# Adding expert rows and Mamba's rows to the output by accumulating transfers, instead of a final pass over the tokens

## The chip, the core and the metric

One core of one Trainium2 chip. The metric is the device time of the kernel in microseconds; three runs of the kernel before gave 1460.31 us as the median (1458.16 to 1464.03). PE is the matrix engine (TensorE), PEld its weight loads, DVE is VectorE, ACT is ScalarE, POOL is GpSimd, SP only issues transfers.

## What is computed

A block of a language model on x of 2 x 2048 tokens with 256 features, everything in float32:

```python
xn = layernorm(x)
out = x + mamba(xn) + ffn(xn)
# mamba: x@W_in -> conv(4 taps) -> silu -> delta, B, C -> scan over the tokens, 512 channels x 16 states
#        y = (scan + u*D) * silu(res);  y @ W_out
# ffn:   softmax over 15 experts, the best 3 of each token, their weights made to sum to 1
#        sum over the 3 of weight * (gelu(g)*h*mult @ fc2 + b2)   + one shared expert of double width
```

## The kernel before, in words

**Stages.** The tokens are cut into NC = 8 chunks of 512 (four blocks of 128 rows). A front part (to about 120 us) makes the layer norm, the gate logits and the routing: for each of the 3 x 4096 pairs of token and expert a slot number (`slot`) and a weight (`wk`), with the slots of an expert padded to whole tiles of 256 rows, at most 62 tiles. Then one loop of 256 steps runs on all engines at once, 32 steps to a chunk. Step q on DVE makes two products (`drive`, L1145) and two scans of 512 tokens (`scan`, L1156); POOL multiplies the states by C (`read_out`, L1089) and keeps the last state (`keep`, L1079); PE sums the products in PSUM (`state_sum`, L693); ACT makes the decays (`decay`, L885), three steps ahead. `read_out(q)` waits for the drive of step q+1, and `scan(q)` for `read_out(q-3)`.

**What is hung on the steps.** The order of the rest is written out by hand, by step number s and by r = s % 32. Steps 8 to 55 spread the tokens: POOL (`spread`, L1056) copies slot and row numbers into place for 24 units and issues 96 indirect DMAs, which write rows of normalized x into `x_slots`; a row is 256 features and the number of the output row. Steps 2 to 65 make the shared expert, eight steps to a chunk; its result plus x is built in `xa[:, 0]` (`add_shared`) and stored by SP in the DRAM array `partial_sums` (L374). From step 69 on an expert tile i starts every three steps (`tile_at`, FIRST = 69, PERIOD = 3): SP loads weights and slot rows, PE turns the rows (`turn_rows`, step -1) and projects (`expert_gate` 0, `expert_up` +2, `expert_out` +4), ACT copies and applies gelu (`copy_rowsT` 0, `gelu` +1, `copy_out` +5), DVE multiplies (`expert_product` +3) and makes the numbers of the output rows (`output_rows`, +1, padding rows get a trash row), POOL scatters (`scatter`, L1091, +6 and +7, 128 rows of 1 KB each) into `expert_outputs`, an array with a row for each pair of token and expert. The scatters wait only for the tile's result, and `copy_out` for the scatters of two tiles back.

**Mamba's rows.** At r = 4 to 7 of the next chunk PE projects Mamba's result of a chunk into the bank `po` (with the experts' second bias, weighted, in the same sum). DVE adds it to `xa[:, 1]`, which holds the chunk's partial sums (`add_out`, L1204, r = 5 and 7), and SP stores it again (L472, r = 10) and loads the next one (L476, r = 20). `po` is shared by many jobs in the fixed order `side`.

**The final pass.** When the loop has ended and all scatters have landed, ACT loads for each chunk the three expert rows of every token (L1038), SP loads the partial sums, DVE makes 12 multiply-adds of 128 x 256 (L1452), SP stores the chunk to `out` (L491).

## Time and profile before

| | |
|---|---|
| median of three runs | 1460.31 us |
| the profiled execution | 1466.89 us, span of its instructions 1465.1 us |
| mean granted PE clock in it | 0.927 of full speed |
| busy: DVE / PE / POOL / ACT | 90% / 79% / 65% / 64% |
| moved by DMA | 310.52 MB |

The span runs from the first to the last instruction or transfer of one profiled execution; the profiled execution's own time is 1.8 us more. Instruction rows give the start, the duration, engine and line, what is written from what, and in square brackets how long the engine had been idle and what released it. The time to landing of a DMA is from its issue to the moment its semaphore is complete. A line number is that of the kernel before.

### The profile page before, as it was taken

To read this page: it belongs to the slowest core of one execution; us is meant where nothing else is said; L and a number is where in the kernel's file an instruction comes from. 1 tells how busy PE (TensorE), PEld (TensorE's weight loads), DVE (VectorE), ACT (ScalarE), POOL (GpSimd) and SP (SyncE) were. 2 spreads that over 40 slices of the span, in tenths; PEclk is the share of its full clock that TensorE was granted. 3 is DMA by queue.
4 is the path that set the end of the run, shared out by engine and by line. 5 is a ranking of instruction groups with operands and counts; after the bars stand their busy time and mean duration, and the time that the engine had idled before them with its cause. 6 is when DMAs were issued, how large, how long until landed. Compare 5 with 4: busy or idle time off the path is not lost.

```text
span 1465.1 us, 19596 instructions
## 1 busy us (share of the span) xinstructions
PE 1161.9 (79%) x5708; PEld 864.6 (59%) x5708; DVE 1314.4 (90%) x1773; ACT 941.9 (64%) x1454; POOL 947.6 (65%) x742
## 2 busy tenths in 40 slices
PE   2755879789888797989888988898979898978710
PEld 1322546456555576767766767677767676867610
DVE  6278988998979999899999998999999999999756
ACT  1234455544546477987888788878888888779400
POOL 3003589988887557776677767777777677677700
PEclk9776999999999899999999999999999998999965
DMA  9971246574554456766676667666766666677498
GB/s 349 421 252 49 97 149 200 175 240 157 187 187 155 164 192 186 254 205 196 222 248 207 207 216 241 198 221 191 246 221 201 209 221 224 205 241 231 140 290 283
DMA packets 125640, 310.52 MB, mean 212 GB/s; under 512 B 14096, under 2 KB 59296, under 8 KB 125408
## 3 DMA queue, kind: packets, MB, share of 16 engines
q1 hardware_dynamic: 98848, 248.35, 51.8%
q0 software_dynamic: 13152, 45.22, 7.9%
q10 hardware_dynamic: 13536, 15.73, 3.1%
q8 instruction: 46, 0.75, 0.2%
q14 instruction: 58, 0.48, 0.1%
HBM read 243.59 MB, written 65.65 MB: 211 GB/s over the span
## 4 chain that ended last, share of the span: by engine, by line
PE 26%; DVE 23%; issue 19%; POOL 18%; ACT 9%; DMA 5%; DVEq 1%; POOLq 0%; SPq 0%; ACTq 0%
POOL scanbuf L1089 12%; DVE scanbuf L1156 7%; DVE y L1145 6%; PE y L693 4%; PE fh L563 4%; PE fh L652 4%; POOL slot_inputs L1073 4%; ACT scanbuf L885 2%; PE po L596 2%; PE po L634 2%; DMA xn_rows<-region 2%; ACT L806 2%; DVE region L1166 2%; PE fh L674 1%; DVE moebuf L1234 1%
## 5 line engine op out<-in xcount | busy, mean ns | idle before, releaser
L1089 POOL TENSOR_TENSOR scanbuf<-scanbuf,spreadbuf 128x1024 f32<-128x1024 f32 x256 | 602.6, 2354 | 278.0 <-DVE y L1145 267.2
L1156 DVE TENSOR_TENSOR_SCAN scanbuf<-scanbuf,state,y 128x512 f32<-128x512 f32 x384 | 468.4, 1258 | 0.0
L885 ACT ACTIVATE scanbuf<-region,am 128x512 f32<-128x512 f32 x512 | 340.0, 715 | 186.3 <-DVE scanbuf L1156 132.2
L1145 DVE TENSOR_TENSOR y<-region,spreadbuf 128x512 f32<-128x512 f32 x512 | 355.6, 737 | 0.0
L693 PE MATMUL y<-ident,scanbuf 128*128 128x128 f32 x2048 | 280.5, 282 | 90.4 <-POOL scanbuf L1089 90.0
L693 PEld LDWEIGHTS y<-ident,scanbuf 128*128 128x128 f32 x2048 | 240.3, 145 | 141.8 <-POOL scanbuf L1089 124.6
L652 PE MATMUL fh<-moebuf,wp 128*128 128x256 f32 x992 | 249.7, 396 | 31.5 <-ACT moebuf L891 29.7
L652 PEld LDWEIGHTS fh<-moebuf,wp 128*128 128x128 f32 x992 | 188.9, 197 | 82.8 <-ACT moebuf L891 41.1
L1095 POOL DMA_INDIRECT expert_outputs<-moebuf,iy x124 | 157.8, 1273 | 23.7 <-issue 17.6
L1156 DVE TENSOR_TENSOR_SCAN scanbuf<-scanbuf,y 128x512 f32<-128x512 f32 x128 | 148.4, 1198 | 0.3 <-ACT scanbuf L885 0.3
L1073 POOL DMA_INDIRECT slot_inputs<-moebuf,ix x96 | 108.0, 1125 | 25.3 <-issue 18.3
L1079 POOL COPY state<-scanbuf 128x2 f32<-128x2 f32 x192 | 56.0, 291 | 100.5 <-DVE scanbuf L1156 99.9
L674 PE MATMUL fh<-wp,moebuf 128*128 128x256 f32 x496 | 119.3, 384 | 0.0
L806 ACT ACT_TABLE_LOAD x87 | 111.6, 1283 | 1.6
L674 PEld LDWEIGHTS fh<-wp,moebuf 128*128 128x128 f32 x496 | 92.1, 193 | 20.2 <-issue 9.7
L563 PE MATMUL fh<-xnTs,wp 128*128 128x512 f32 x192 | 88.2, 599 | 6.8 <-ACT act L919 6.8
L1166 DVE SCALAR_TENSOR_TENSOR region<-xr,cw,region 128x512 f32<-128x512 f32 x96 | 75.2, 824 | 19.8 <-ACT region L818 19.8
L905 ACT ACT_TABLE_LOAD x62 | 79.5, 1283 | 1.1
L596 PE MATMUL po<-win,xnT 128*128 128x256 f32 x256 | 65.3, 400 | 14.9 <-ACT sresT L831 14.6
L585 PE MATMUL po<-xnT,win 128*128 128x512 f32 x128 | 64.6, 629 | 15.4 <-ACT region L818 9.9
L571 PE MATMUL fh<-wp,act 128*128 128x256 f32 x256 | 70.6, 425 | 0.0
L634 PE MATMUL po<-wout,gatedbuf 128*128 128x256 f32 x256 | 65.6, 400 | 0.0
(136 smaller groups left out, 1442.6 us busy)
## 6 DMA issues: line engine op xcount, KB each, us to landing
spreadbuf<-bc_rows SPq DMA_DIRECT2D x256, 512.0 KB, 4.9
wp<-in_packs SPq DMA_DIRECT2D x62, 514.0 KB, 5.3
moebuf<-slot_inputs SPq DMA_DIRECT2D x62, 257.0 KB, 5.4
wp<-in_packs SPq DMA_DIRECT2D x62, 257.0 KB, 4.9
slot_inputs<-gatedbuf POOLq DMA_DIRECT2D x17, 899.5 KB, 28.5
region<-expert_outputs ACTq DMA_DIRECT2D x24, 512.0 KB, 6.4
partial_sums<-xa SPq DMA_DIRECT2D x16, 512.0 KB, 6.0
xa<-partial_sums SPq DMA_DIRECT2D x16, 512.0 KB, 5.0
```

The lines of the kernel that those rows point to most:

```text
L563: mm = pe.matmul(bank[:, :], w1[f // NF][:, m, ft * P:(ft + 1) * P], src[:, m, :], start=(m == 0), stop=(m == KM - 1))
L652: mm = pe.matmul(fh[bank][:, f * ST:(f + 1) * ST], w1[i % 2][:, m, ft * P:(ft + 1) * P], xsT[i % 2][:, m, :], start=(m == 0), stop=(m == K ...
L674: mm = pe.matmul(fh[0][:, t * DM:(t + 1) * DM], eact[i % 2][:, f, t * P:(t + 1) * P], w2[i % 2][:, f, :], start=(f == 0), stop=(f == NF - 1))
L693: mm = pe.matmul(yT[q % 2][:, t * P:(t + 1) * P], hC[q % 3][:, i, t * P:(t + 1) * P], ident[:, :], is_transpose=True, start=False, stop=False,
L806: sa.preload_act_table_set("natural_log_exp_and_others")
L885: e = sa.activation(dA[q % DAR][:, i, :], delta[:, d, :], ACT.Exp, scale=am[:, at:at + 1])
L1073: gp.indirect_dma_start(x_slots[:, :], bass.IndirectOffsetOnAxis(ix[j][:, k * NT + t:k * NT + t + 1], 0), stage[j][:, t, :], None).then_in ...
L1089: gp.tensor_tensor(hC[q % 3], h[q % 3], Cb[k % 2], ALU.mult).then_inc(s_hC, 1)
L1095: gp.indirect_dma_start(y_rows[:, :], bass.IndirectOffsetOnAxis(iy[i % 4][:, t:t + 1], 0), ys[i % 2][:, t, :], None).then_inc(s_mys[i % 2] ...
L1145: dv.tensor_tensor(dBu[i][:, :], du[:, d, :], Bb[k % 2][:, i, :], ALU.mult).then_inc(s_dBu, 1)
L1156: dv.tensor_tensor_scan(h[q % 3][:, i, :], dA[q % DAR][:, i, :], dBu[i][:, :], 0.0 if first else state[:, at:at + 1], ALU.mult, ALU.add).t ...
L1166: dv.scalar_tensor_tensor(out=U[c % 2][:, j, :], in0=xr[:, j, k:k + TC], scalar=cw[:, j, k:k + 1], in1=U[c % 2][:, j, :], op0=ALU.mult, op ...
```

## The change

What it does: a slot row gets a second extra element, the pair's weight, and padding rows carry a row number outside the output. `copy_out` on ACT scales each row by its weight, taken from the slot rows by a new small copy (`take_row_weights`). `scatter` adds the rows directly to `out` by an accumulating indirect DMA, in which numbers out of bounds are skipped. Waits keep two accumulations from working on the same rows at once: the first scatter of a tile waits for the scatters of the tile before, and for Mamba's accumulations issued before it. The shared expert's sum goes to `out` by a plain store. Mamba's bank is copied by ACT (`take_out`) into `xa[:, 1]`, and POOL adds that to `out` by an accumulating DMA of 512 KB (`add_mamba_rows`), at steps 41, 74, 107, 137, 170, 203 and 233 and once at the end, after the scatters issued before it have landed. `add_out`, the stores and loads of partial sums at r = 10 and r = 20 and the whole final pass are gone. Core of the diff:

```diff
-    ROW = DM + 1
+    ROW = DM + 2
+    RN, RW = DM, DM + 1
+    NOWHERE = float(2 * B * L)
...
             def store_shared(c):
                 sp.wait_ge(s_oc, 2 * c + 2)
-                sp.dma_start(partc[c], xa[:, 0, :, :]).then_inc(s_xst, 16)
+                sp.dma_start(outc[c], xa[:, 0, :, :]).then_inc(s_xst, 16)
...
                 at_least(sp, s_iy, i - 1)
+                at_least(sp, s_ow, i - 1)
                 sp.dma_start(xs[i % 2][:, :, :], xsl[i]).then_inc(s_mx[i % 2], 16)
...
-                if r == 10 and c > 0:
-                    sp.wait_ge(s_sv, after("out", c - 1, 1))
-                    sp.dma_start(partc[c - 1], xa[:, 1, :, :]).then_inc(s_pst, 16)
-                elif r == 20:
-                    sp.wait_ge(s_xst, (c + 1) * 16)
-                    at_least(sp, s_pst, c * 16)
-                    sp.dma_start(xa[:, 1, :, :], partc[c]).then_inc(s_xa[1], 16)
-                    if c + 2 < NC:
-                        load_xnT(c + 2)
+                if r == 20 and c + 2 < NC:
+                    load_xnT(c + 2)
...
             def copy_out(i):
                 sa.wait_ge(s_m2, i + 1)
                 at_least(sa, s_mys[i % 2], i // 2 * NST * 16)
-                sa.activation(ys[i % 2][:, :, :], fh[0][:, :].rearrange("p (t d) -> p t d", d=DM), ACT.Copy)\
-                    .then_inc(s_my, 1)
+                sa.wait_ge(s_ow, i + 1)
+                for t in range(NST):
+                    e = sa.activation(ys[i % 2][:, t, :], fh[0][:, t * DM:(t + 1) * DM], ACT.Copy,
+                                      scale=ow[i % 4][:, t:t + 1])
+                e.then_inc(s_my, 1)
+
+            def take_row_weights(i):
+                sa.wait_ge(s_mx[i % 2], (i // 2 + 1) * 16)
+                at_least(sa, s_my, i - 3)
+                sa.activation(ow[i % 4][:, :], xs[i % 2][:, :, RW], ACT.Copy).then_inc(s_ow, 1)
+
+            def take_out(c, half):
+                sa.wait_ge(s_sf, after("out", c, half))
+                at_least(sa, s_pst, c * 16)
+                sa.activation(xa[:, 1, 2 * half:2 * half + 2, :], po[:, :].rearrange("p (t d) -> p t d", d=DM),
+                              ACT.Copy).then_inc(s_sv, 1)
...
+                    gp.tensor_copy(stage[j][:, :, RW], wk[:, lo:lo + NT]).then_inc(s_row, 1)
+                    gp.wait_ge(s_row, 3 * unit + 3)
...
             def scatter(i, t):
                 if t == 0:
                     gp.wait_ge(s_my, i + 1)
                     gp.wait_ge(s_iy, i + 1)
-                gp.indirect_dma_start(y_rows[:, :], bass.IndirectOffsetOnAxis(iy[i % 4][:, t:t + 1], 0),
-                                      ys[i % 2][:, t, :], None).then_inc(s_mys[i % 2], 16)
+                    gp.wait_ge(s_xst, NC * 16)
+                    at_least(gp, s_mys[(i + 1) % 2], (i + 1) // 2 * NST * 16)
+                    at_least(gp, s_pst, mamba_rows_added(FIRST + PERIOD * i + 6) * 16)
+                gp.indirect_dma_start(out_rows, bass.IndirectOffsetOnAxis(iy[i % 4][:, t:t + 1], 0),
+                                      ys[i % 2][:, t, :], None, bounds_check=B * L - 1, oob_is_err=False,
+                                      compute_op=ALU.add).then_inc(s_mys[i % 2], 16)
+
+            def mamba_rows_at(q):
+                c, r = q // 32 - 1, q % 32
+                if c < 0 or r not in (9, 10, 11) or (q - FIRST) % PERIOD != 2:
+                    return None
+                return c
...
+            def add_mamba_rows(c, tiles_scattered):
+                gp.wait_ge(s_sv, after("out", c, 1))
+                gp.wait_ge(s_xst, (c + 1) * 16)
+                for i in range(2):
+                    at_least(gp, s_mys[i], (tiles_scattered + 1 - i) // 2 * NST * 16)
+                gp.dma_start(outc[c], xa[:, 1, :, :], accum_op=ALU.add).then_inc(s_pst, 16)
...
-            def add_out(c, half):
-                dv.wait_ge(s_sf, after("out", c, half))
-                dv.wait_ge(s_xa[1], (c + 1) * 16)
-                rows = xa[:, 1, 2 * half:2 * half + 2, :]
-                dv.tensor_tensor(rows, rows, po[:, :].rearrange("p (t d) -> p t d", d=DM), ALU.add).then_inc(s_sv, 1)
...
-                dv.tensor_tensor(iy[i % 4][:, :], xs[i % 2][:, :, DM], trash[i % 2], ALU.max).then_inc(s_iy, 1)
+                dv.tensor_copy(iy[i % 4][:, :], xs[i % 2][:, :, RN]).then_inc(s_iy, 1)
...
+            tok_of = rows_of[:, 0:NC * TOPK * NT].rearrange("p (c k t) -> p k c t", k=TOPK, t=NT)
+            for k in range(TOPK):
+                fr.done(dv.tensor_scalar(tok_of[:, k], tok_of[:, k], float(-2 * ST - k * B * L), None, ALU.add))
```

Removed with it, not shown: the final pass on SP (L481 to L507), on ACT (L1031 to L1039) and on DVE (L1444 to L1458).

## Rows read from the trace of the kernel before

**Rows 1.** The page, busy time of the engines over the whole span.
```profile
PE 1161.9 (79%) x5708; PEld 864.6 (59%) x5708; DVE 1314.4 (90%) x1773; ACT 941.9 (64%) x1454; POOL 947.6 (65%) x742
```

**Rows 2.** Windows by stage: us, busy us of each engine, PE clock, DMA share, GB/s.
```profile
175.00:457.00 282.00, 239.01 (x1005) 153.66 (x1004) 256.20 (x277) 141.66 (x208) 243.93 (x238) 0.96 0.54 180
...
540.00:1379.00 839.00, 737.09 (x3967) 594.50 (x3965) 819.51 (x1082) 692.52 (x1077) 610.60 (x420) 0.97 0.66 217
...
1401.00:1465.10 64.10, 0.00 (x0) 0.00 (x0) 39.57 (x95) 0.00 (x0) 0.00 (x0) 0.51 0.88 291
```

**Rows 3.** Chain of waits from 175 to 457 us, share of each line.
```profile
by line: POOL scanbuf L1089 26.2%; POOL slot_inputs L1073 19.2%; PE fh L563 13.8%; issue 13.0%; PE y L693 4.7%; PE po L585 3.1%; POOL state L1079 2.2%; POOL moebuf L1070 2.1%; PE fh L571 2.1%; DVE y L1145 1.8%; POOL ix L1069 1.7%; ACT scanb
```

**Rows 4.** Timeline of the end (start, us, engine, line): POOL, then DVE.
```profile
1383.04 0.96 POOL L1095 DMA_INDIRECT expert_outputs<-moebuf,iy  x1 [0.30 <-issue]
...
1399.85 0.69 DVE L1208 TENSOR_TENSOR xa<-xa,po 128x512 f32<-128x512 f32 x1 [5.26 <-PE po L634]
```

**Rows 5.** Groups of instructions by line: busy us, mean ns, idle before.
```profile
L913 ACT ACTIVATE moebuf<-fh 128x512 f32<-128x512 f32 x62 | 36.2, 583 | 19.5 <-PE fh L674 19.5
...
L1213 DVE TENSOR_TENSOR iy<-moebuf,rows_of 128x2 uint32<-128x2 f32 x62 | 16.2, 262 | 0.0
...
L1208 DVE TENSOR_TENSOR xa<-xa,po 128x512 f32<-128x512 f32 x16 | 10.9, 681 | 19.4 <-PE po L634 19.3
L1070 POOL COPY moebuf<-rows_of 128x4 f32<-128x4 f32 x24 | 10.8, 451 | 0.0
...
L1054 POOL DMA_DIRECT2D slot_inputs<-gatedbuf x18 | 9.9, 558 | 13.7 <-DMA region<-in_x 13.7
```

**Rows 6.** DMA issues, KB, us to landing: from 540 to 1379, then from 1400 us.
```profile
xa<-partial_sums SPq DMA_DIRECT2D x7, 512.0 KB, 6.1
partial_sums<-xa SPq DMA_DIRECT2D x6, 512.0 KB, 6.7
...
xa<-partial_sums SPq DMA_DIRECT2D x7, 512.0 KB, 4.4
partial_sums<-xa SPq DMA_DIRECT2D x1, 512.0 KB, 4.7
```

**Rows 7.** Scatters (L1095): all, ns and starts; their landings; landings from 1379 us.
```profile
L1095 POOL DMA_INDIRECT expert_outputs<-moebuf,iy x124: 956/1271/1459, 552.0 to 1388.4; - x124
...
DMA to landing us min/median/max: 2.4/5.6/7.7
...
DMA to landing us min/median/max: 2.4/2.4/3.7
```

**Rows 8.** Waits from 540 to 1379 us (last row: whole span): us, times, longest.
```profile
PEld fh L652 <- ACT moebuf L891: 41.1, 33, 3.2
...
DVE moebuf L1234 <- PE fh L652: 10.6, 6, 3.3
...
DVE xa L1208 <- PE po L634: 2.7, 4, 1.1
...
DVE wp L1275 <- DMA wp<-in_packs: 7.4, 1, 7.4
```

**Rows 9.** Timeline of POOL around step 203, from 1146 to 1160 us.
```profile
1146.79 1.27 POOL L1095 DMA_INDIRECT expert_outputs<-moebuf,iy  x1 [0.16 <-issue]
...
1149.21 2.34 POOL L1089 TENSOR_TENSOR scanbuf<-scanbuf,spreadbuf 128x1024 f32<-128x1024 f32 x1 [0.72 <-DVE y L1145]
...
1154.88 2.35 POOL L1089 TENSOR_TENSOR scanbuf<-scanbuf,spreadbuf 128x1024 f32<-128x1024 f32 x1 [3.20 <-DVE y L1145]
1157.38 1.43 POOL L1095 DMA_INDIRECT expert_outputs<-moebuf,iy  x1 [0.15 <-issue]
...
1159.93 2.35 POOL L1089 TENSOR_TENSOR scanbuf<-scanbuf,spreadbuf 128x1024 f32<-128x1024 f32 x1 [0.72 <-DVE y L1145]
```

**Rows 10.** Timeline of ACT and of PE, same stretch.
```profile
1158.88 0.90 ACT L897 ACTIVATE wp<-wp 128x256 f32<-128x256 f32 x2
...
1167.55 3.78 PE L652 MATMUL fh<-moebuf,wp 128*128 128x256 f32 x8 [2.94 <-ACT moebuf L891]
```

101 lines of the change are left out of this document (24 added, 77 removed).

## The prediction

> **What bounds the kernel now.** I read the busy times first [rows 1]: VectorE (DVE) works 90% of the span, so the mean says DVE. The mean hides four stages, so the windows come next [rows 2]. From 175 to 457 us, where tokens are spread into the slots, DVE is busy 91% and POOL 86%; the chain of waits of that stage [rows 3] lies 51% on POOL's lines, with part of its 13% "issue" between them, and a good 20% on PE. From 540 to 1379 us, the expert tiles beside Mamba's scan, DVE is busy 819.5 of 839 us (98%), PE 88%, ACT 83% and POOL 73%: DVE is the bound there. From 1379 to 1401 us the last tile and the last output projection drain. From 1401 to 1465.1 us only DVE and the DMA queues work: this is the final pass.
>
> **The final pass goes (a gain).** Before, DVE makes Mamba's last sum at 1399.85 + 0.69 = 1400.5 us [rows 4]; after that come 8 chunks of loads, 12 multiply-adds each and a store, to 1465.1. That is 64.6 us. What takes its place: ACT copies the bank instead of DVE adding it (0.58 us for a copy of that size [rows 5], against 0.69: nothing), then POOL issues one accumulating transfer of 512 KB and waits for it. Nothing in the trace accumulates. Its lower bound is the plain store of the same bytes at that moment, 4.7 us [rows 6]; its upper bound is that plus a load of the same bytes, 4.4 us, so 9.1. I take 7.0, in the middle, since reads and writes can overlap but the sum can't start before the old row is there. With 0.5 us for POOL's issue (one issued there takes 0.56 [rows 5]): **64.6 - 7.5 = 57.1 us gained**. The last scatters don't delay it: the last tile but one has its second one out at 1383.04 [rows 4]; landing 7 us later it would let the last tile's two out at 1390 and 1391.4, and these land by 1398.5 at the price of the scatters below, ahead of the copy at 1400.5.
>
> **Spreading (a loss).** Each of 24 units gets a third small copy on POOL, the weight into the row, like the copy of the row number: 0.451 us [rows 5], 24 x 0.451 = 10.8 us. Bounds: nothing where POOL waits anyway, 10.8 where it is the chain. With POOL's share of the chain at about 60% (51% and its issue gaps) I take 6.5. The first of Mamba's eight accumulations (after step 41) is issued in this stage and nobody waits for it soon: 0.5 us for its issue. Together **+7**. The three additions to the row numbers at the start of DVE are on 32 columns (about 0.2 us each) and lie before DVE's wait of 7.4 us for the shared weights [rows 8]; if that wait weren't there they would cost 0.6.
>
> **DVE in the tile stage (a gain).** Two additions per chunk leave DVE, 12 of the 16 between 457 and 1379 us, at 0.681 us [rows 5]: 8.2 us, and 2.7 us of DVE's waits for the projection [rows 8] go with them. DVE has no other slack (98%), so most of the 10.9 counts; ACT and PE hold some back: **-9**. What is late next on DVE is the product of an expert tile, which waits 10.6 us in all for PE already [rows 8].
>
> **ACT (a small loss).** The copy of a tile's result becomes two with a scale: the nearest row is the pair of scaled copies of the same width, 0.90 us from first to last [rows 10], against 0.583 [rows 5], so +0.32 x 62 = 20 us. PE's turning of the next tile's rows waits for this copy, and ACT's copy of those rows is what PE's first projection waits for 33 times in 62 [rows 8]. So it counts for half the tiles, and there only in part, because DVE sets the pace: I take +5, bounds 0 and 20. The 62 copies of two weights per row (DVE's of the same shape takes 0.26 us [rows 5]) stand behind that copy in ACT's queue and ahead of nothing urgent: the decay is made three steps ahead, and ACT has 17% of the stage idle [rows 2]. ACT's take-over of the 14 bank copies (0.6 us and a wait for PE of some 0.2 to 1 us) has the same cover; without it these two would cost about 15 + 14 us. SP loses 16 transfers and gets one more wait (for the weights taken two tiles back), past long before. **+5**.
>
> **The scatters' new wait.** The first scatter of a tile now waits until the two of the tile before have landed. Behind it on POOL stands the read-out (L1089) of the next step; for it wait PE and, two steps later, the scan. The distance from a tile's second scatter to the next tile's first is 10.6 us in one place (1146.79 to 1157.38 [rows 9]); on average a tile takes (1388.4 - 1.3 - 552.0) / 61 = 13.7 us (1.3 is the last pair's own distance), less some 4.2 between its own two scatters, so 9.5 [rows 7]. A plain scatter lands 5.6 us after its issue (2.4 to 7.7) [rows 7]. For the accumulating one: not under 5.6, and not over twice that, 11.2, if the row is first read in a trip as long as the write. Without load, in the drain, a scatter lands in 2.4 us [rows 7]; so 3.2 of the 5.6 are queueing, and one more trip adds about 1.5: I take 7.1, nearest to the plain scatter. That is under 9.5: **nothing**. Single ones that land late are covered by POOL's slack of 3.1 us per tile (three read-outs of 2.35, two scatters of 1.27 [rows 7, 9] and about 1.0 of state copies and gaps make 10.6 of 13.7). If the descriptors take POOL longer than 1.27 us, the same slack covers 1.5 us per scatter. Padding rows are now left out instead of going to the trash rows, which can only help.
>
> **Mamba's accumulations (a loss).** Seven are issued inside the loop; for six a scatter waits in the next step. Take the one after step 203 [rows 9]: its second scatter was issued at 1146.79 and would land at 1153.9, while POOL is free at 1151.56: 2.3 us of waiting. The transfer goes out at 1153.9; the next read-out (1154.88) isn't hurt. A plain store of 512 KB lands in 6.7 us under load, a load in 6.1 [rows 6]: bounds 6.7 and 12.8; I take 9.0, so it lands at 1162.9. The scatter due at 1157.38 waits 5.5 us, and the read-out due at 1159.93 is 5.5 late, and with it everything on PE. PE idles 2.9 us there before its next projection [rows 10], and POOL has its slack of about 3 us in the next tile; about 1.5 us should reach DVE. Six of these: **+9** (bounds 0 at 6.7 us, 40 at 12.8).
>
> **Sum.** -57.1 + 7 + 0 - 9 + 5 + 0 + 9 = -45 us. The durations are those of the profiled execution, 1466.9 us outside and 1465.1 inside, 6.6 above the median of the runs shown; the terms don't change with that, so 1460.3 - 45 = 1415.5, and I forecast **1416**.
>
> **Rivals.**
> *A. The 512 KB accumulations land late* (12.8 us, read and write one after the other). For: the old rows must be there before the sums can be written. Against: rows follow one another, so that one's read can go beside another's write, and DMA is only 66% busy [rows 2]. The scatter is then 9.3 us late, 6.5 of it reaches DVE, six times: 39 in place of 9, and 2 at the end: 1448. Chance 0.10.
> *B. ACT and POOL become the chain*: the longer copies count in full (20 in place of 5), the spreading too (11 in place of 6.5), and DVE's gain is lost to waits for PE by a third: 1416 + 15 + 4 + 3 = 1438. For: PE waits for ACT in half the tiles. Against: DVE at 98%. Chance 0.14.
> *C. Slower: the scatters form a chain.* A tile can't be shorter than one landing plus the 4.1 us that a scatter, the state's copy and a read-out take between its own two scatters. With the upper bound of 11.2 us it takes 15.3 in place of 13.7: 1.6 x 61 = 98 us, all on POOL and behind it DVE, at every tile: 1416 + 98 = 1514. It decides from a landing of 9.6 us; the gain is eaten at 9.6 + 45/61 = 10.3. Against: the longest plain landing is 7.7. Chance 0.12.
> That an accumulation in the DMA path reads two sources, and that both reads go down the same ring, so that such a transfer runs at half the rate of a copy, is what the Trainium skill says (Collectives: The Full Stack, section The bandwidth ceiling: the fold count and why AG ≠ RS ≠ AR). By that rule A and C are the forecast as far as a landing is moving of bytes; the trace has no accumulating transfer and can't say, but a landing of 2.4 us without load against 5.6 with load says that a scatter is mostly waiting, not bytes.
> *D. All is covered*: no stall, no loss on ACT, none in spreading: 1416 - 21 = 1395. It lies at the end of the forecast's own case.
>
> **How the numbers follow.** The forecast's case (1398 to 1432) has 0.64, A 0.10, B 0.14, C 0.12. The range 1398 to 1450 takes in the forecast, B and A, and leaves out C and D. This kernel's measurement can tell about 0.5% (7 us) from no change. Faster by more than that is the forecast, B and most of A: 0.84; the rest of A and the near side of C: 0.04; slower: 0.12.
>
> **What would show it.** Right: the span ends 7 to 9 us after ACT's last bank copy; scatters land in 6 to 9 us; POOL idles before its first scatter of a tile only in some six places, by 4 to 7 us; DVE stays at 97% or more in the tile stage, which gets shorter by a few us; the spreading stage is 5 to 10 us longer. Wrong: a tile period that equals a landing plus 4 us (C), gaps of 9 us and more on POOL six times (A), more of PE's waits for ACT's copies (B). A scatter landing above 10 us would make the forecast wrong in sign.

## The result, and the profile after

Four executions of the changed kernel took 1438.70 to 1442.11 us, median 1441.27, and four of the kernel before, in turn with them, 1458.16 to 1468.90, median 1462.17. The ratio is 0.985 (95% interval 0.9809 to 0.9891): faster by 22 us, give or take 6, which is 1.5% and clear of the noise. The forecast was a gain of 45, so the sign is right, the time lies within the range given, and half of the gain is missing. The profiled execution took 1442.11 us outside and spans 1440.2. Its busy times, against [rows 1]:

```profile
PE 1166.6 (81%) x5708; PEld 867.7 (60%) x5708; DVE 1314.9 (91%) x1664; ACT 969.7 (67%) x1594; POOL 1037.1 (72%) x775
```

PE is the same. ACT has 28 us more (the scaled halves, the copies of the weights and those of the bank), POOL 90 us more, of which some 75 in the tile stage. DVE has lost 109 instructions and is not a microsecond less busy. The windows of the three stages, against [rows 2] (stretch, its length, then busy us and instructions of PE, PEld, DVE, ACT, POOL, the granted clock of TensorE, DMA share, GB/s):

```profile
175.00:457.00 282.00, 237.38 (x989) 152.44 (x987) 259.37 (x272) 139.97 (x206) 249.65 (x258) 0.96 0.55 175
540.00:1407.50 867.50, 744.04 (x3967) 599.61 (x3965) 855.08 (x1072) 717.11 (x1208) 684.93 (x426) 0.96 0.71 202
1407.50:1440.20 32.70, 17.21 (x72) 12.66 (x72) 3.35 (x6) 3.12 (x6) 11.98 (x7) 0.81 0.13 17
```

The tile stage now lasts until 1407.5, where the last scan starts; before, that was 1377.7. So 29.8 us are lost ahead of the end, and about 55 are gained behind it. **The end** went as forecast. The timeline of all engines from 1429 us (start, us, engine, line; in brackets the idle time before and what ended it), and the last accumulation's landing:

```profile
1429.56 0.60 ACT L878 ACTIVATE xa<-po 128x512 f32<-128x512 f32 x1 [5.26 <-PE po L585]
1430.45 1.37 POOL L1084 DMA_DIRECT2D out<-xa  x1 [9.46 <-ACT xa L878]
...
DMA to landing us min/median/max: 5.9/5.9/5.9
```

ACT's last copy ends at 1430.16, POOL issues at 1430.45, the transfer lands 5.9 us later at 1436.35, and the span ends at 1440.2. From the last sum to the end it is 10.0 us in place of 64.6: 54.6 gained.

**The tile stage** is where the time went. All scatters (L1064), then all 512 KB accumulations (L1084): counts and ns, what their engine waited for, who waited for them, landings; against [rows 7] and [rows 6]:

```profile
L1064 POOL DMA_INDIRECT out<-moebuf,iy x124: 1551/1850/3278, 555.2 to 1419.4; - x124
...
DMA to landing us min/median/max: 2.7/6.1/9.2
```
```profile
L1084 POOL DMA_DIRECT2D out<-xa x8: 1367/1373/1433, 375.4 to 1430.4; - x8
its engine sat idle before it (us, times) until:
  DMA out<-moebuf,iy: 10.8, 5
  ACT xa L878: 9.5, 1
who waited for it (us, times):
  POOL out L1064: 18.7, 3
...
DMA to landing us min/median/max: 5.9/8.5/10.6
```

A scatter lands in 6.1 us, but it keeps POOL for 1.85 us where it was 1.27. A 512 KB accumulation lands in 8.5 us, up to 10.6, and keeps POOL for 1.37. The place that the forecast worked out, step 203, against [rows 9] (POOL's timeline; L1084 is the accumulation):

```profile
1162.40 1.85 POOL L1064 DMA_INDIRECT out<-moebuf,iy  x1 [0.15 <-issue]
...
1164.82 2.35 POOL L1053 TENSOR_TENSOR scanbuf<-scanbuf,spreadbuf 128x1024 f32<-128x1024 f32 x1
1169.20 1.37 POOL L1084 DMA_DIRECT2D out<-xa  x1 [2.04 <-DMA out<-moebuf,iy]
...
1170.50 2.57 POOL L1053 TENSOR_TENSOR scanbuf<-scanbuf,spreadbuf 128x1024 f32<-128x1024 f32 x1
1180.15 1.92 POOL L1064 DMA_INDIRECT out<-moebuf,iy  x1 [7.08 <-DVE y L1137]
...
1181.56 3.02 POOL L1053 TENSOR_TENSOR scanbuf<-scanbuf,spreadbuf 128x1024 f32<-128x1024 f32 x1
```

The accumulation waits 2.04 us for its own tile's scatters (forecast 2.3), lands 10.1 us after its issue, and the next tile's first scatter stands 7.08 us (forecast 5.5; the profile names DVE's product of 1174.35 as releaser, but the scatter goes out 0.9 us after the landing at 1179.3, and DVE had long been done). From the read-out of that step (1164.82) to the second one after it (1181.56) it is 16.7 us, and was 10.7 [rows 9].

**How DVE loses time without waiting.** DVE's idle time in the stage fell, from 19.3 to 12.3 us. Its busy time grew from 818.2 (until 1377.7) to 855.1 us, although ten additions of 0.68 us had gone from this stretch. The groups of its instructions in the tile stage, kernel before, then after (shapes, busy us, mean ns, idle before):

```profile
L1156 DVE TENSOR_TENSOR_SCAN scanbuf<-scanbuf,state,y 128x512 f32<-128x512 f32 x298 | 363.5, 1258 | 0.0
L1145 DVE TENSOR_TENSOR y<-region,spreadbuf 128x512 f32<-128x512 f32 x362 | 240.1, 706 | 0.0
...
L1166 DVE SCALAR_TENSOR_TENSOR region<-xr,cw,region 128x512 f32<-128x512 f32 x60 | 43.1, 756 | 0.0
```
```profile
L1148 DVE TENSOR_TENSOR_SCAN scanbuf<-scanbuf,state,y 128x512 f32<-128x512 f32 x300 | 365.8, 1258 | 2.8 <-POOL scanbuf L1053 2.8
L1137 DVE TENSOR_TENSOR y<-region,spreadbuf 128x512 f32<-128x512 f32 x362 | 260.2, 761 | 0.0
...
L1158 DVE SCALAR_TENSOR_TENSOR region<-xr,cw,region 128x512 f32<-128x512 f32 x60 | 52.3, 911 | 0.0
...
L1220 DVE SCALAR_TENSOR_TENSOR moebuf<-fh,wp,moebuf 128x256 f32<-128x256 f32 x120 | 50.8, 462 | 4.9 <-PE fh L603 4.9
L1199 DVE CAST iy<-moebuf 128x2 uint32<-128x2 f32 x60 | 25.1, 419 | 0.0
```

A scan takes 1258 ns in both. A product of two arrays in SBUF (L1145, now L1137) went from 706 to 761 ns, 362 times; a convolution tap (L1166, now L1158) from 756 to 911, 60 times; the cast of the scatters' row numbers takes 419 ns on average, with a median of 273. The products' median is 686 ns, as if nothing had happened: it is single instructions that are long. The timeline of DVE, then of POOL, at the second tile behind the last in-loop accumulation:

```profile
1330.36 3.90 DVE L1199 CAST iy<-moebuf 128x2 uint32<-128x2 f32 x1
1334.18 1.29 DVE L1137 TENSOR_TENSOR y<-region,spreadbuf 128x512 f32<-128x512 f32 x2
1335.38 2.44 DVE L1148 TENSOR_TENSOR_SCAN scanbuf<-scanbuf,state,y 128x512 f32<-128x512 f32 x2
1337.75 3.75 DVE L1137 TENSOR_TENSOR y<-region,spreadbuf 128x512 f32<-128x512 f32 x2
```
```profile
1329.00 5.23 POOL L1053 TENSOR_TENSOR scanbuf<-scanbuf,spreadbuf 128x1024 f32<-128x1024 f32 x2
1336.38 1.57 POOL L1064 DMA_INDIRECT out<-moebuf,iy  x1 [2.15 <-DVE y L1137]
1337.39 2.93 POOL L1053 TENSOR_TENSOR scanbuf<-scanbuf,spreadbuf 128x1024 f32<-128x1024 f32 x1
```

The pair of products at 1337.75 takes 3.75 us, where the one at 1334.18 takes 1.29. What differs is POOL: its read-out (L1053) runs from 1337.39 to 1340.3, beside the long pair; and DVE's cast of 3.90 us ends at 1334.26, when a pair of read-outs ends (1334.23). In the kernel before, a read-out waits for the products of the next step (the wait on `s_dBu` ahead of it serves only this order) and so begins as DVE begins the two scans, 2.44 us, and ends with them, 2.35 us later. A read-out that comes late reaches past the scans into DVE's next instructions, and they are held until it is through. Counted over the tile stage, with each instruction of DVE other than a scan taken against the median of its line, and called beside a read-out if the two overlap by 0.3 us or more: 63 stood beside a read-out before and lost 8.5 us; 136 do now and lose 53.1. All others lose 2.1 and 0.7. Together that is 43.3 us more; less the 6.8 of the ten additions that went it is 36.5 of the 36.9 by which DVE's busy time grew.

Not every instruction of DVE is held. Of the 136, 65 have all their inputs in SBUF, and they lose 53.4 us; the other 71 (the product of an expert tile, L1220, and Mamba's gate, L1193) have one input in a PSUM bank, and they lose nothing (-0.3 us). The scans belong to the second kind, since the products that they read lie in PSUM banks (`dBu`), and they keep their 1258 ns. That fits the place of a read-out beside scans. The split is read from the kernel and the trace; no run here moves an operand from one memory to the other. Why the read-outs are late the experiments tell.

### The profile page after: what moved, and what is told of

Same layout as the page of the kernel before. It is cut to its first block and busy times, and to the rows that moved or that the text cites. A ratio compares the mean times of both kernels' runs of the same rounds, so it can differ in the third digit from the quotient of the medians.

```text
span 1440.2 us, 19584 instructions
## 1 busy us (share of the span) xinstructions
PE 1166.6 (81%) x5708; PEld 867.7 (60%) x5708; DVE 1314.9 (91%) x1664; ACT 969.7 (67%) x1594; POOL 1037.1 (72%) x775
## 5 line engine op out<-in xcount | busy, mean ns | idle before, releaser
L1053 POOL TENSOR_TENSOR scanbuf<-scanbuf,spreadbuf 128x1024 f32<-128x1024 f32 x256 | 645.7, 2527 | 175.0 <-DVE y L1137 165.3
L1148 DVE TENSOR_TENSOR_SCAN scanbuf<-scanbuf,state,y 128x512 f32<-128x512 f32 x384 | 468.3, 1258 | 2.8 <-POOL scanbuf L1053 2.8
L644 PE MATMUL y<-ident,scanbuf 128*128 128x128 f32 x2048 | 285.8, 285 | 122.2 <-POOL scanbuf L1053 122.0
L1137 DVE TENSOR_TENSOR y<-region,spreadbuf 128x512 f32<-128x512 f32 x512 | 377.1, 779 | 0.0
L1064 POOL DMA_INDIRECT out<-moebuf,iy x124 | 227.2, 1832 | 60.4 <-DMA out<-xa 18.7
L1043 POOL COPY state<-scanbuf 128x2 f32<-128x2 f32 x192 | 115.7, 603 | 99.1 <-DVE scanbuf L1148 98.9
L1037 POOL DMA_INDIRECT slot_inputs<-moebuf,ix x96 | 108.5, 1130 | 25.7 <-issue 18.7
L1158 DVE SCALAR_TENSOR_TENSOR region<-xr,cw,region 128x512 f32<-128x512 f32 x96 | 86.5, 941 | 18.8 <-ACT region L769 18.8
L536 PE MATMUL po<-xnT,win 128*128 128x512 f32 x128 | 64.6, 629 | 15.7 <-ACT region L769 11.0
L856 ACT ACTIVATE moebuf<-fh,wp 128x256 f32<-128x256 f32 x124 | 52.1, 471 | 22.5 <-PE fh L603 21.8
```

Of the source, the lines that this page charges most:

```text
L644: mm = pe.matmul(yT[q % 2][:, t * P:(t + 1) * P], hC[q % 3][:, i, t * P:(t + 1) * P], ident[:, :], is_transpose=True, start=False, stop=False,
L856: e = sa.activation(eact[i % 2][:, f, :], fh[1][:, f * ST:(f + 1) * ST], ACT.Gelu, bias=wp[i % 2][:, B1 + NF + f:B1 + NF + f + 1])
L1037: gp.indirect_dma_start(x_slots[:, :], bass.IndirectOffsetOnAxis(ix[j][:, k * NT + t:k * NT + t + 1], 0), stage[j][:, t, :], None).then_in ...
L1043: gp.tensor_copy(state[:, at:at + NS], h[q % 3][:, :, TC - 1]).then_inc(s_st, 1)
L1053: gp.tensor_tensor(hC[q % 3], h[q % 3], Cb[k % 2], ALU.mult).then_inc(s_hC, 1)
L1064: gp.indirect_dma_start(out_rows, bass.IndirectOffsetOnAxis(iy[i % 4][:, t:t + 1], 0), ys[i % 2][:, t, :], None, bounds_check=B * L - 1, o ...
```

## The experiments

All ratios are to the kernel before, which ran between them on the same chip (its medians were 1461.6, 1465.6, 1463.6 and 1462.1 us in the four sets). Between two ratios there is an uncertainty of some 6 us, so the start of the last scan in each profiled execution is given beside them. A profiled execution can stand off its median too: that of e2 took 1426.6 us, 8.3 above, and that of e10 1434.3, 4.1 below. "In-loop accumulations" are the seven ahead of the last one.

| kernel | median us | ratio (95%) | last scan at |
|---|---|---|---|
| before | 1462.2 | 1 | 1377.7 |
| after | 1441.3 | 0.985 (0.9809 to 0.9891) | 1407.5 |
| e1, in-loop accumulations left out | 1415.4 | 0.968 (0.9653 to 0.9707) | 1385.3 |
| e2, no scatter waits for them | 1418.3 | 0.9701 (0.9678 to 0.9723) | 1392.3 |
| e4, plain stores, with the waits | 1428.5 | 0.9777 (0.9757 to 0.9798) | 1400.8 |
| e5, plain scatters | 1432.2 | 0.9805 (0.9784 to 0.9827) | 1396.8 |
| e6, tile behind each one step later | 1427.1 | 0.9722 (0.968 to 0.9763) | 1394.4 |
| e7, SP waits for the last | 1439.7 | 0.9829 (0.9785 to 0.9873) | 1404.5 |
| e8, e7 and the last in halves | 1437.2 | 0.9822 (0.9789 to 0.9855) | 1405.0 |
| e10, one copy per unit | 1438.4 | 0.9837 (0.981 to 0.9864) | 1399.7 |
| e11, e1 with plain scatters | 1405.1 | 0.9581 (0.9544 to 0.9618) | 1372.4 |
| e12, e1 with one unscaled copy | 1413.2 | 0.9634 (0.959 to 0.9679) | 1379.4 |
| e14, e1 with DVE copying the bank | 1422.1 | 0.9728 (0.9695 to 0.976) | 1388.1 |
| e13, e11 with a fill behind scatters | 1411.0 | 0.9633 (0.9584 to 0.9683) | 1379.7 |
| e15, e11 without the order wait | 1634.2 | 1.1156 (1.1099 to 1.1213) | 1604.4 |
| e16, e1, scatters one step later | 1418.6 | 0.9706 (0.9649 to 0.9763) | 1381.6 |
| e9, e6 + e8 + e10 | 1416.8 | 0.9682 (0.9656 to 0.9708) | 1387.3 |
| e17, e9, scatters one step later | 1422.7 | 0.9718 (0.967 to 0.9767) | 1385.6 |

**First set: the in-loop accumulations and the scatters.** The theory is the forecast's, with the Mamba term too small; the rivals are the traffic of the transfers, and the scatters.

e1 leaves out the seven accumulations and both kinds of wait for them; POOL only marks that xa is free:

```diff
-                    add_mamba_rows(mamba_rows_at(q), max(0, (q - FIRST - 7) // PERIOD + 1))
+                    gp.wait_ge(s_sv, after("out", mamba_rows_at(q), 1))
+                    gp.sem_inc(s_left, 1)
...
-                    at_least(gp, s_pst, mamba_rows_added(FIRST + PERIOD * i + 6) * 16)
```

> The seven accumulations of Mamba's rows inside the loop are left out, and with them the waits for them and before them; the rest stands (so Mamba's rows of chunks 0 to 6 are missing in the output). Theory W (the waits around these transfers cost the loop its 30 us): the jumps of 4 to 9 us behind steps 107, 137, 170, 203 and 233 vanish, the loop's last scan starts at about 1378 us instead of 1406, the time is 1411 to 1417 us. Rival P (POOL is too full: accumulating scatters take 1.85 us instead of 1.27, all over the loop): the loop stays at 1395 or more, the time is over 1430. A mixture would lie between and be told apart by the steps.

Measured 1415.4 us, ratio 0.968: the seven cost 0.985 - 0.968 = 0.017 of 1462, 25 us. They were forecast at 9 and half a microsecond of issue. The last scan was expected at about 1378 and came at 1385.3, 22.2 us sooner than in the changed kernel, so some 8 us of the loop's 29.8 have another cause. Most of what is left of the 25 lies at the very end: with POOL waiting for the last landing as before, the span ends 1.4 us after it, where it was 3.8. Why that stretch is shorter stays open.

e2 keeps them but lets them add to an array of their own, so that the next scatter has nothing to wait for:

```diff
-                    at_least(gp, s_pst, mamba_rows_added(FIRST + PERIOD * i + 6) * 16)
...
-                gp.dma_start(outc[c], xa[:, 1, :, :], accum_op=ALU.add).then_inc(s_pst, 16)
+                to = outc[c] if c == NC - 1 else aside[c].rearrange("p (t d) -> p t d", d=DM)
+                gp.dma_start(to, xa[:, 1, :, :], accum_op=ALU.add).then_inc(s_pst, 16)
```

> The seven accumulations go to an array of their own (chunks 0 to 6 of Mamba's rows are missing in the output), so the next tile's scatter need not wait for them; the wait for the scatters before each of them is kept. Theory W, with the landing of 512 KB as the main part: 5 to 7 us of POOL's waiting go away six times, and some 20 of the 30 us come back, 1416 to 1424 us. Rival I (the price is the issue and the wait before it): nearly nothing comes back, 1435 or more. Rival P: nothing comes back either.

1418.3 us: 22 of the 25 us come back without the next scatter's wait, and some 3 (not apart from nothing by the runs) are left for the accumulation's issue and traffic. The array of its own has runs of 4 KB where out has rows of 1 KB, so this part is not quite the same. Its rows (L1085; the last line is of all eight, and the seven alone have a median of 8.3) against after's 1373 ns:

```profile
L1085 POOL DMA_DIRECT2D mamba_rows_aside<-xa x7: 927/930/991, 378.1 to 1303.9; - x7
L1085 POOL DMA_DIRECT2D out<-xa x1: 1368/1368/1368, 1415.4 to 1415.4; - x1
...
DMA to landing us min/median/max: 5.2/7.2/9.3
```

e4 makes all eight plain stores to such an array and keeps the waits:

```diff
-                gp.dma_start(outc[c], xa[:, 1, :, :], accum_op=ALU.add).then_inc(s_pst, 16)
+                gp.dma_start(aside[c].rearrange("p (t d) -> p t d", d=DM), xa[:, 1, :, :]).then_inc(s_pst, 16)
```

> All eight transfers of Mamba's rows are plain stores of 512 KB to an array of their own, issued by POOL at the same places behind the same waits, and waited for by the scatters (Mamba's rows are missing in the output). This measures the add itself. If the add costs a read in a row with the write: landings fall from about 10 to about 7 us, 3 us less waiting at six places, of which a half reaches the time, and 1 to 2 us less at the end: 1428 to 1434 us. If the landing is the software queue's and not the add's: landings of 9 to 10 us and the time of the changed kernel, 1439 to 1443.

The plain store keeps POOL for 0.6 us and lands in 6.4:

```profile
L1085 POOL DMA_DIRECT2D mamba_rows_aside<-xa x8: 600/615/615, 378.6 to 1423.2; - x8
...
DMA to landing us min/median/max: 3.0/6.4/7.7
```

1428.5 us, 0.985 - 0.9777 = 0.0073, 11 us under the changed kernel. About 3 of them are the last one's landing, 3.1 us against 5.9. The other 8 are what the adding and the rows of 1 KB cost in the loop, together: the seven in-loop transfers land in 8.7 us on average in the changed kernel, in 7.4 in e2 (adding, runs of 4 KB) and in 5.9 here (plain, runs of 4 KB). The remaining 17 of the 25 (15.5 by the last scans) would be there with such plain stores too: they come of the rule that no scatter may pass the transfer.

e5 scatters plainly to an array of its own, as before the change, with all waits kept:

```diff
-                gp.indirect_dma_start(out_rows, bass.IndirectOffsetOnAxis(iy[i % 4][:, t:t + 1], 0),
+                gp.indirect_dma_start(y_rows[:, :], bass.IndirectOffsetOnAxis(iy[i % 4][:, t:t + 1], 0),
...
-                                      compute_op=ALU.add).then_inc(s_mys[i % 2], 16)
```

> The scatters write plainly into an array of their own, with all waits and the skipped padding rows kept (the experts' rows are missing in the output). Theory W: away from the accumulations a step takes what it took, because DVE sets the pace there; POOL's issues fall from 1.85 back to 1.3 us, so it catches up sooner after each long wait: 5 to 10 us, 1431 to 1436 us. Rival P: the POOL time of 124 x 0.57 = 71 us comes back for the greater part, 1420 or less.

1432.2 us, 0.9805: 6.6 us less than the changed kernel, at the edge of what runs can tell; the last scans come 10.7 us sooner. POOL's 72 us of longer issue (124 x 0.58) were forecast as covered.

**Second set.** e6 is the whole computation; the tile behind each in-loop accumulation scatters one step later, so that the landing has a step more:

```diff
+            late = [i for i in range(SLOT_TILES) if mamba_rows_at(FIRST + PERIOD * i + 5) is not None]
...
-                if tile_at(q, 6) is not None:
+                if tile_at(q, 6) is not None and tile_at(q, 6) not in late:
...
-                    scatter(tile_at(q, 7), 1)
+                    scatter(tile_at(q, 7), 0 if tile_at(q, 7) in late else 1)
+                elif tile_at(q, 8) is not None and tile_at(q, 8) in late:
+                    scatter(tile_at(q, 8), 1)
```

> Everything is computed. Behind each accumulation of Mamba's rows in the loop the next tile's two scatters go out one step later (+7 and +8 instead of +6 and +7), so the 512 KB have two steps, 9 to 10 us, to land instead of one. If the wait for that landing is what costs (leaving it out gave 1418.3 us, against 1441.3): POOL waits at most 1 to 2 us there, the following tile's scatter waits 1 to 2 us for the late one, and the time is 1418 to 1427 us. If the delay of a tile's scatters costs as much as the wait (the next tile's scatter follows the late one by one step only and waits for it): 1434 or more.

1427.1 us, ratio 0.9722: 14 to 19 us of the 22 come back (by medians, by ratios). POOL's timeline around step 203 again:

```profile
1160.32 1.37 POOL L1084 DMA_DIRECT2D out<-xa  x1 [0.39 <-issue]
...
1163.26 2.34 POOL L1053 TENSOR_TENSOR scanbuf<-scanbuf,spreadbuf 128x1024 f32<-128x1024 f32 x1
...
1168.30 2.34 POOL L1053 TENSOR_TENSOR scanbuf<-scanbuf,spreadbuf 128x1024 f32<-128x1024 f32 x1 [2.57 <-DVE y L1140]
1172.20 1.84 POOL L1064 DMA_INDIRECT out<-moebuf,iy  x1 [1.55 <-DMA out<-xa]
```

A read-out (1168.30) goes by while the transfer is under way, and the scatter stands 1.55 us in place of 7.08.

e7 has SP wait for the last landing at the program's end, and not POOL:

```diff
-            gp.wait_ge(s_pst, NC * 16)
+            sp.wait_ge(s_pst, NC * 16)
```

> Everything is computed. SP waits for the last accumulation instead of POOL, so that POOL's closing drain (3.3 us in the trace of the changed kernel, after the landing) can run beside the landing of the last 512 KB. If the drain only waits for POOL's own pipeline: the end comes 3 us sooner, 1438 us. If the drain waits for POOL's outstanding transfers: no change, 1441 us.

By the trace the last issue is at 1427.04 and lands 6.0 later, and the span ends at 1435.0: 2.0 us after the landing, where it was 3.8. But the same stretch is 1.4 us in e1 and 4.7 in e5, in both of which POOL waits itself, so the 1.8 us are not shown to come of the change; and the runs (0.9829 against 0.985) can't tell them from nothing.

e11 is e1 with the plain scatters of e5 (the diffs of both), so that nothing else moves:

> The seven accumulations in the loop are left out as before (1415.4 us), and the scatters write plainly into an array of their own besides (Mamba's rows of chunks 0 to 6 and all expert rows are missing in the output). This asks what the accumulating scatter costs where nothing else waits. If it is hidden behind DVE, as forecast: 1413 to 1416 us. If its longer issue (1.83 against 1.28 us) reaches the time by a tenth to a fifth of 124 x 0.55 us: 1402 to 1409 us.

0.968 - 0.9581 = 0.0099, 14.5 us, and the last scans 13.0 sooner. This is the price of the accumulating scatters alone. It isn't the wait between tiles: in e1 no read-out, scatter or accumulation in the tile stage waited for a scatter's landing. What is longer is the issue, 1845 ns in e1, and here:

```profile
L1065 POOL DMA_INDIRECT expert_outputs<-moebuf,iy x124: 974/1272/1460, 550.4 to 1384.5; - x124
...
DMA to landing us min/median/max: 2.1/5.5/7.3
```

e12 is e1 with ACT's one unscaled copy of a tile's result and without the copies of the weights:

```diff
-                sa.wait_ge(s_ow, i + 1)
-                for t in range(NST):
-                    e = sa.activation(ys[i % 2][:, t, :], fh[0][:, t * DM:(t + 1) * DM], ACT.Copy,
-                                      scale=ow[i % 4][:, t:t + 1])
-                e.then_inc(s_my, 1)
+                sa.activation(ys[i % 2][:, :, :], fh[0][:, :].rearrange("p (t d) -> p t d", d=DM), ACT.Copy)\
+                    .then_inc(s_my, 1)
```

> The seven accumulations in the loop are left out as before (1415.4 us), and ACT copies a tile's result in one unscaled copy, without the copy of the weights (the expert rows reach the output unweighted). The forecast priced this part at 5 us of the loop, bounds 0 and 20: 1410 us. If ACT's longer copies hold up PE's turning of the next rows in most tiles: 1403 or less. If DVE covers them: 1415.

0.968 - 0.9634 = 0.0046, 6.7 us with an uncertainty of its own size; the last scans come 5.9 us sooner. The forecast had 5.

**Third set.** e14 is e1 with DVE, not ACT, copying the projection's bank:

```diff
+            def take_out(c, half):
+                dv.wait_ge(s_sf, after("out", c, half))
+                at_least(dv, s_left, c)
+                dv.tensor_copy(xa[:, 1, 2 * half:2 * half + 2, :], po[:, :].rearrange("p (t d) -> p t d", d=DM))\
+                    .then_inc(s_sv, 1)
```

> The seven accumulations in the loop are left out (ratio 0.968 to the kernel before without more), and Mamba's bank is copied by DVE at the place of the old addition instead of by ACT. The forecast priced leaving DVE at 9 us: then 1424 us, or a ratio of 0.974. If ACT's copy costs as much as DVE's did (waits for PE included): no difference, 0.968.

0.9728 - 0.968 = 0.0048, 7 us (give or take 6), the last scans 2.8 us later. Forecast 9.

e10 is the whole computation, with row number and weight side by side in one array, so that a spread unit needs one copy for both:

```diff
-                    gp.tensor_copy(stage[j][:, :, RN], rows_of[:, lo:lo + NT]).then_inc(s_row, 1)
-                    gp.tensor_copy(stage[j][:, :, RW], wk[:, lo:lo + NT]).then_inc(s_row, 1)
-                    gp.wait_ge(s_row, 3 * unit + 3)
+                    gp.tensor_copy(stage[j][:, :, RN:RW + 1], rw[:, lo:lo + NT, :]).then_inc(s_row, 1)
+                    gp.wait_ge(s_row, 2 * unit + 2)
```

> The changed kernel with the row number and the weight side by side in one table, so that POOL makes one copy per unit instead of two. The forecast priced the second copy at 6.5 us (0 to 10.8). At 6.5: a ratio of 0.981 against the changed kernel's 0.985. From the trace of the changed kernel, in which step 64 comes 2.5 us later than before and 3.4 us more than step 0: 2 to 4 us, a ratio of 0.982 to 0.984. If it is covered: 0.985.

By the runs a gain of 1.9 us that can't be told from none. By the traces: from the first scan to the first scan of step 32, after half of the units, it is 181.0 us before, 184.6 in the changed kernel and 180.8 here. To the first scan of step 64, behind all units, it is 368.1, 371.5 and 365.3 us. So the third copies cost 3.8 us in 12 units and 6.2 in all 24 (forecast 6.5), while the stage as a whole grew by 3.4. To that point e5 to e8, which spread as the changed kernel does, took 369.5 to 373.8 us, and e9 and e17, with one copy, 367.0 and 364.5, so these differences are good to some 2 us.

e8 is e7 with the last accumulation split in two, each half going out behind its own bank copy:

```diff
-            add_mamba_rows(NC - 1, SLOT_TILES)
-            gp.wait_ge(s_pst, NC * 16)
+            for i in range(2):
+                gp.wait_ge(s_mys[i], SLOT_TILES // 2 * NST * 16)
+            for half in range(2):
+                gp.wait_ge(s_sv, after("out", NC - 1, half))
+                gp.dma_start(outc[NC - 1][:, 2 * half:2 * half + 2, :], xa[:, 1, 2 * half:2 * half + 2, :],
+                             accum_op=ALU.add).then_inc(s_pst, 16)
```

> The changed kernel with SP waiting for the last accumulation (ratio 0.983) and that accumulation in two halves, the first of them issued 6 us earlier, when ACT has copied the first half of the bank. If the landing of the last 512 KB is moving of bytes: the second half lands about 2 us sooner, 1437 us or a ratio of 0.9815. If it is a fixed trip: no difference.

0.9822 against e7's 0.9829: about 1 us, not settled.

e9 puts e6, e8 and e10 together:

> A version to beat both: the scatters behind each accumulation one step later (ratio 0.972 alone), SP waiting for the last accumulation in two halves (2 to 4 us) and one copy per unit in the spreading (2 to 4 us). If these add up: a ratio of 0.967, 1414 us. If the loop's losses are covered by each other: 0.970.

1416.8 us, ratio 0.9682 (0.9656 to 0.9708): faster than the changed kernel by 24 us and than the kernel before by 46. It is the best version of the whole computation.

**Fourth set: how POOL's lateness reaches DVE.** e1 and e11 differ by 13 to 14.5 us, yet DVE is idle for less in e1 (16.5 against 21.2 us in the tile stage). Its busy time is what differs: 828.9 against 810.7 us.

e13 is e11 with a fill of a spare tile on POOL behind each scatter:

```diff
+                at_least(gp, s_pad, NST * i + t)
+                gp.memset(spare[:, :], 0.0).then_inc(s_pad, 1)
```

> The kernel with plain scatters and without the in-loop accumulations, and on POOL a fill of a spare tile (128x512, 0.52 us at the program's start) behind each of the 124 scatters, so that a scatter occupies POOL for about 1.8 us again, as the accumulating one does; the output is that of the kernel it is made from. Theory P (the 14.5 us between the accumulating and the plain scatters are POOL's occupied time: it makes the read-outs late, so that they fall beside DVE's two-input instructions, which are then held until the read-out ends): the ratio to the kernel before returns to about 0.966 to 0.968 (about 1413 to 1416 us), DVE's products of L1140 or near average 0.73 to 0.74 us again in place of 0.706 in the tile stage, and DVE's last scan starts at 1383 to 1387. Rival Q (they are the transfers: more bytes read by an accumulating scatter slow other loads): the ratio stays at 0.958, the last scan at 1372 to 1374, the products at 0.706.

The products' group in the tile stage, and the fill at one scatter:

```profile
L1142 DVE TENSOR_TENSOR y<-region,spreadbuf 128x512 f32<-128x512 f32 x362 | 250.1, 733 | 0.0
```
```profile
584.49 1.28 POOL L1067 DMA_INDIRECT expert_outputs<-moebuf,iy  x1 [0.17 <-issue]
585.77 0.54 POOL L1070 MEMSET spare<- 128x512 f32 x1
```

The products average 733 ns (706 in e11, 737 in e1), with the transfers of e11. What DVE loses beside read-outs is 8.5 us in e11, 20.9 here and 26.3 in e1; beside a fill alone it loses 1.3. The last scans come at 1379.7, 7.3 of the 13.0 us; the ratio 0.9633 makes it 7.6 of the 14.5. So the rival that it is the transfers' traffic alone falls, and POOL's occupied time makes at least about half. The fill is also a little too short: from the start of a scatter to the end of the read-out right behind it (medians, where POOL doesn't idle between them) it is 3.85 us in e11, 4.27 with the fill and 4.38 with the accumulating scatter. Whether that and the scatter of the runs make up the other half, or the traffic has a part in it, stays open. (The read-outs' own records are longer behind accumulating scatters, mean 2527 ns in the changed kernel and 2355 in e13, because they begin 0.4 to 0.5 us before the issue's record ends. It is the same time counted twice.)

e15 is e11 without the order wait:

```diff
-                if q + 1 < NQ:
-                    gp.wait_ge(s_dBu, 2 * q + 4)
```

> The kernel with plain scatters and without the in-loop accumulations, whose read-out on POOL no longer waits until DVE has made the products of the next step (a wait that serves only the order: the read-out doesn't read them). The read-out then starts beside those products and not beside the scans. Theory P (a two-input instruction of DVE is held while POOL's read-out runs): the products get longer, by up to a read-out (2.35 us) in each step of about 3.7 us, and the kernel is slower by far: over 50 us, up to some 400. Rival R (the long records of DVE's instructions are waits for something else that is late, such as the buffer of the read-out): the products stay at 0.7 us, and the time is the same within 5 us or a little less, since the read-outs come earlier.

1634.2 us, 229 more than e11. DVE's groups in the tile stage, and one step of it on DVE, then on POOL:

```profile
L1136 DVE TENSOR_TENSOR y<-region,spreadbuf 128x512 f32<-128x512 f32 x374 | 386.7, 1076 | 0.0
L1147 DVE TENSOR_TENSOR_SCAN scanbuf<-scanbuf,state,y 128x512 f32<-128x512 f32 x311 | 379.3, 1258 | 0.0
```
```profile
709.38 2.44 DVE L1147 TENSOR_TENSOR_SCAN scanbuf<-scanbuf,state,y 128x512 f32<-128x512 f32 x2
711.74 3.44 DVE L1136 TENSOR_TENSOR y<-region,spreadbuf 128x512 f32<-128x512 f32 x2
```
```profile
711.91 2.72 POOL L1053 TENSOR_TENSOR scanbuf<-scanbuf,spreadbuf 128x1024 f32<-128x1024 f32 x1 [2.17 <-DVE scanbuf L1147]
```

The read-out starts at 711.91, with the products, and the pair takes 3.44 us in place of 1.29. Beside a read-out stand 313 of DVE's instructions that aren't scans, and they lose 235.7 us: the 223 that read SBUF alone lose 235.5, the 90 with an input in a PSUM bank 0.2. The scans keep their 1258 ns. So the read-out holds DVE's instructions, and its place beside the scans is worth 229 us to this kernel.

e16 is e1 with both scatters of each tile one step later (7 and 8 in place of 6 and 7):

```diff
-                if tile_at(q, 6) is not None:
-                    scatter(tile_at(q, 6), 0)
-                elif tile_at(q, 7) is not None:
-                    scatter(tile_at(q, 7), 1)
+                if tile_at(q, 7) is not None:
+                    scatter(tile_at(q, 7), 0)
+                elif tile_at(q, 8) is not None:
+                    scatter(tile_at(q, 8), 1)
```

> The kernel without the in-loop accumulations, with both scatters of every tile one step later (steps 7 and 8 of the tile's schedule in place of 6 and 7), everything else the same. Theory P: what DVE loses hangs on which of its instructions stands beside the late read-out. The step after the first scatter has now, beside two products, the expert tile's product, which reads the PSUM bank and takes 0.84 us, so POOL can catch up there: fewer held instructions, the excess of DVE over its medians falls from 26 us towards 10 to 20, and the time by as much: 0.960 to 0.966 of the kernel before. Rival Q (the loss is on the queues): no change against 0.968, within 0.003.

The held time falls as the theory has it, from 26.3 to 15.7 us beside read-outs. The kernel isn't faster: DVE's waits grow by 7.1 us (16.5 to 23.6), so the last scans come only 3.7 us sooner, and from them to the end of the span it is 35.3 us in place of 30.9, since the last tile's scatters are later. Ratio 0.9706 against 0.968: given back. Theory P had 0.960 to 0.966 and missed; by the time alone the rival (no change within 0.003) was right, and only the held time speaks for P.

e17 is e9 with the same shift, but for the tile ahead of each accumulation:

> The whole computation: the best version so far (each tile behind an accumulation one step later, the last accumulation in halves with SP waiting for it, one copy per unit) with both scatters of every tile one step later, but for the tile right ahead of an accumulation. Theory P: faster than that version (0.968) by what the shift alone gives, 0.960 to 0.966; the tile ahead of an accumulation follows its neighbour after one step in place of two and waits for its landing, 1 to 2 us each, seven times, which may eat the gain: then 0.966 to 0.972. Rival Q: 0.968 to 0.972.

0.9718, not better than e9 (0.9682), for the same reasons: the last scans 1.8 us sooner, the rest 5.4 us longer. Its ratio lies in the ranges of both theories and decides nothing.

## Why the prediction came out right in sign and short by half

- **The final pass** (57.1 forecast): 54.6. The landing of the last accumulation was taken as 7.0 between 4.7 and 9.1 and is 5.9; that was 1.1 too much. Missed was what comes after: 3.8 us from the landing to the end of the span, most of it POOL's close (1.4 to 4.7 in the other kernels in which POOL waits for the last landing). Unloaded, the accumulation of 512 KB took 5.9 us and e4's plain store, to longer runs, 3.1; with runs of 4 KB in both, the shortest landings are 5.2 (e2) and 3.0 (e4). The rule of the Trainium skill in the prediction (Collectives: The Full Stack, section The bandwidth ceiling: the fold count and why AG ≠ RS ≠ AR) has an accumulating transfer at half the rate of a copy, and these pairs come near it. For the scatters of 128 KB it doesn't show: 6.1 us accumulating against 5.5 plain (e1, e11), and for the loop's 512 KB it shows in part: 7.4 against 5.9 on average (e2, e4).
- **Spreading** (+7): the third copies cost 6.2 us by the traces (e10; forecast 6.5) and 2 by the runs, unsettled; the stage as a whole grew by 3.4. The term is of the right size at most.
- **DVE's additions** (-9): 7 by e14's runs, give or take 6, and 2.8 by its last scan. The sign stands, the size is open. **ACT** (+5): 6.7 and 5.9 by e12. It stands, so rival B (the copies in full, 20) fell.
- **The scatters** (0): 14.5 us by e11 against e1, some 7 in the full kernel (e5), where part of it hides under the other waits. The landing was no longer than forecast (7.1 forecast, 6.1 measured, maximum 9.2), and rival C with it fell: a tile is not a landing plus 4 us. The step that failed is the sentence "If the descriptors take POOL longer than 1.27 us, the same slack covers 1.5 us per scatter". They take 1.85, well within 1.27 + 1.5. But the slack was counted as POOL's idle time over a tile, and what matters is not whether POOL catches up within the tile but whether each read-out stands beside the scans. What of a late read-out reaches past the scans is lost to DVE at once if it meets an instruction that reads SBUF alone (e15), and POOL's later idleness gives nothing back.
- **Mamba's accumulations** (+9): 25 us, the largest miss. The landing isn't it: the six that a scatter may wait for land in 6.1 to 10.6 us, 8.7 on average, and 9.0 was forecast. Where the transfer lands in 10.1 and 10.6 us, the scatter stands 7 to 7.7 us and not 5.5. The step that failed is "about 1.5 us should reach DVE": at step 203, from the read-out of that step to the fourth after it, it was 21.3 us before (1149.21 to 1170.51) and is 25.0 now (1164.82 to 1189.81), 3.7 us lost. PE's idle 2.9 us and POOL's slack were taken as cover; the lateness, handed to the next two or three read-outs, held DVE's instructions instead. Two pairs of them make 3.5 us of it, taps of 2.24 us in place of 1.40 and products of 3.95 in place of 1.29, beside the read-outs of 1181.56 and 1186.41 (DVE, the changed kernel):

```profile
1183.55 2.24 DVE L1158 SCALAR_TENSOR_TENSOR region<-xr,cw,region 128x512 f32<-128x512 f32 x2
1185.72 3.95 DVE L1137 TENSOR_TENSOR y<-region,spreadbuf 128x512 f32<-128x512 f32 x2
```

  The forecast wasn't of one piece here either: rival A takes 2.8 us of cover off a wait of 9.3, and the same off 5.5 would have left 2.7 at each place, 16 us for six. By e2, 22 of the 25 us are the wait; by e4, some 8 of them hang on the transfer being an accumulation to rows of 1 KB. The mechanism of rival A, a landing of 12.8 us, wasn't it.
- **The sum** with the measured terms: -54.6 + 6 + 14.5 or 7 - 7 + 6 + 25 is between -18 and -10, and 2.4 us less if the part of e1's 25 that lies behind the last landing, and so in the 54.6 already, is left out. Measured are -21 to -22. Each term has an error of some 6 us, so they agree with the whole to that and no closer. (In the prediction's own sum, 1460.3 - 45 is 1415.3 and not 1415.5.) The gain that failed to come is 25 - 9 = 16 us of waits behind the accumulations, and 7 to 14 us of longer issues.
- The prediction's own signs: "the span ends 7 to 9 us after ACT's last bank copy" (10.0, for POOL's close), "POOL idles before its first scatter of a tile only in some six places, by 4 to 7 us" (three by the accumulation's name, 18.7 us, and others put down to DVE; up to 7.7), "DVE stays at 97% or more" (98.6%), "the stage gets shorter by a few us" (it got 29.8 longer) and "the spreading stage is 5 to 10 us longer" (3.4 by the first scan of step 64). DVE's share and the longer stage together are the sign to read: an engine that is busier and no quicker.

## What to carry to other kernels

Work on POOL has a place beside certain instructions of DVE, and slack counted over a period says nothing of it: before an issue on POOL gets longer or waits, ask beside which instruction of DVE the next one will run, and where that one's inputs lie: here those with an input in PSUM lost nothing. Where DVE is the bound and its busy time grows while its instructions become fewer, compare the mean of each of its lines with the median. And when accumulating transfers replace a final pass, what is gained is the pass; what is paid is that writers to the same rows must be kept in order, so give each such wait a step in which its engine does other work (e6: 14 to 19 us for a few changed lines).
